# One decoder layer on eight cores: row sums of all units taken from added probabilities, query and key weights loaded in halves, new orders

## What was changed

The four loads that held a query and a key block of 128 columns each (512 KB) become eight of 256 KB, each with its own place to land, semaphore, `loadH` and `loadL`; the masks and some biases are loaded at other points. In units 0, 1, 2, 4, 5 and 6 the probabilities of all four key tiles are added into `P_sum` by GpSimd and VectorE, in unit 3 those of three tiles, and the row sum is one matmul per head on `P_sum` (`P`). In the cross attention, the 64 queries that only the first key tile reaches are summed by a matmul of their own. Unit 7 is as before. The lists of all engines have new orders and banks.

```diff
-ADDED = (0, 1, 2)
+CHAINS = {0: (0, 1, 2, 3), 1: (0, 1, 2, 3), 2: (0, 1, 2, 3), 3: (0, 1, 2), 4: (0, 1, 2, 3), 5: (0, 1, 2, 3), 6: (0, 1, 2, 3)}
...
-LOADS = ([("QK", 0), ("QK", 1), ("V", 0), ("V", 1), ("QK", 2), ("QK", 3), ("KV2", 0), ("O", 0), ("O", 1),
-          ("Q2", 0), ("Q2", 1), ("F", 0), ("F", 1), ("O2", 0), ("O2", 1)] + [("F", i) for i in range(2, CHUNKS)])
+LOADS = ([("WQ", g) for g in range(GROUPS)] + [("WK", g) for g in range(GROUPS)]
+         + [("V", 0), ("V", 1), ("KV2", 0), ("O", 0), ("O", 1), ("Q2", 0), ("Q2", 1), ("F", 0), ("F", 1), ("O2", 0), ("O2", 1)]
...
+         + [("F", i) for i in range(2, CHUNKS)])
 LOAD = {name: n for n, name in enumerate(LOADS)}
...
-FIRST_PLACE = {"QK": 0, "V": 4, "O": 6, "KV2": 8, "Q2": 0, "O2": 2}
+FIRST_PLACE = {"WQ": 0, "WK": 0, "V": 4, "O": 6, "KV2": 8, "Q2": 0, "O2": 2}
...
+def landing_of(name):
+
+    return PLACES + name[1] if name[0] == "WK" else place_of(name)
...
-    xT.0.1@1 warm.17@0 warm.13@2 warm.15@7 xT.0.0@6 xT.0.3@0 xT.0.2@2 Q.0@7 K.0@1 K.1@0 M.0.0@1234 Q.1@5 Q.2@2 M.0.1@1367 V.2@0 V.0@3 turn.0@0
-    S.0.0@4567 V.1@0 M.1.0@7654 S.0.1@0123 K.2@4 M.1.1@7653 V.3@0 M.2.0@1234 turn.1@7 AV.0.0@0 AV.0.1 S.1.0@4567 AV.0.2 AV.0.3 R.0 AV.1.0@1
-    S.1.1@4567 K.4@3 Q.3@2 M.2.1@0456 AV.1.1 AV.1.2 AV.1.3 R.1 K.3@0 warm.18@2 warm.20@3 turn.2@1 S.2.0@4567 M.3.0@0123 warm.19@2 M.3.1@2456
-    AV.2.0@7 AV.2.1 S.2.1@0123 K.6@5 K.5@6 turn.3@4 AV.2.2 S.3.0@0123 AV.2.3 R.2 R.3.0.0@4 R.3.0.1@5 AV.3.0.0 AV.3.0.1 R.3.1.0 S.3.1@0123
-    Wo.0.0.0@7 AV.3.1.0 AV.3.1.1 R.3.1.1 R.3.2.1 AV.3.2.0 R.3.2.0 AV.3.2.1 R.3.3.1 R.3.3.0 AV.3.3.0 AV.3.3.1 Wo.0.0.1 Wo.0.1.0@0 Wo.0.0.2
-    Wo.0.0.3 Wo.0.1.1 Wo.0.1.2 Wo.0.1.3 v2.2@7 v2.1@1 K.7@6 v2.3@0 xT.1.0@2 xT.1.1@5 v2.0@4 Q.4@1 warm.21@0 M.4.0@0234 warm.22@1 M.4.1@7651
...
+    warm.8@2 warm.21@0 warm.15@0 warm.5@6 warm.1@5 warm.10@7 warm.26@4 warm.9@1 warm.3@7 warm.17@5 warm.11@2 warm.13@5 xT.0.1@4 xT.0.0@3 xT.0.2@2 warm.7@6
+    warm.2@0 Q.0@7 xT.0.3@0 Q.1@3 K.0@4 K.1@0 M.0.0@1752 V.0@6 M.0.1@4507 K.2@2 V.1@4 turn.0@5 M.1.0@7610 S.0.0@2345 V.2@0 M.1.1@4375 Q.2@0 S.0.1@1234
+    V.3@5 turn.1@6 M.2.0@2031 S.1.0@4567 AV.0.0@2 AV.0.1 P.0 AV.0.2 AV.0.3 S.1.1@4567 Q.3@1 AV.1.0@3 AV.1.1 AV.1.2 AV.1.3 P.1 M.2.1@1465 K.3@2 K.4@0
+    turn.2@1 S.2.0@4567 M.3.0@3120 warm.20@0 warm.6@7 warm.14@0 M.3.1@0657 S.2.1@1234 AV.2.0@6 AV.2.1 Wo.0.0.0@5 turn.3@7 S.3.0@1234 AV.2.2 AV.2.3 P.2
+    AV.3.0.0@7 S.3.1@0123 Wo.0.0.1 AV.3.0.1@4 AV.3.1.0 AV.3.1.1 AV.3.2.1 AV.3.2.0 AV.3.3.0 R.3.3.0 P.3.0 R.3.3.1 P.3.1 AV.3.3.1 Wo.0.1.0@3 Wo.0.0.2
+    Wo.0.0.3 Wo.0.1.1 Wo.0.1.2 Wo.0.1.3 K.7@5 v2.1@6 v2.2@1 K.6@3 xT.1.0@0 xT.1.1@2 K.5@7 Q.4@1 v2.0@3 M.4.1@4625 M.4.0@7130 Q.7@5 v2.3@6 Q.5@0 turn.4@3
+    S.4.0@4567 warm.18@1 S.4.1@0123 M.5.1@7310 AV.4.0@6 AV.4.1 M.5.0@5342 Q.6@1 P.4 AV.4.2 R.4.0 AV.4.3 M.6.0@7154 turn.5@0 S.5.0@0123 M.6.1@5674
+    S.5.1@0123 AV.5.0@5 AV.5.1 M.7.0@2703 turn.6@1 R.5.0 AV.5.2 AV.5.3 P.5 S.6.0@0123 M.7.1@5764 S.6.1@0123 Wo.1.1.0@5 sum.1.1 turn.7@7 S.7.0@0123
+    AV.6.0@6 AV.6.1 R.6.0 AV.6.2 P.6 AV.7.0.0@7 AV.6.3 S.7.1@1234 AV.7.0.1@0 R.7.1.0 R.7.0.1 AV.7.1.0 R.7.0.0 AV.7.1.1 R.7.1.1 R.7.2.1 R.7.3.1 AV.7.2.1
+    AV.7.3.1 Wo.1.0.0@2 Wo.1.0.1 Wo.1.0.2 Wo.1.0.3 Wo.1.1.1 Wo.1.1.2 Wo.1.1.3 warm.22@4 warm.4@7 warm.16@6 warm.0@4 warm.23@0 warm.27@3 warm.12@2
+    warm.24@5 xT.2.0@1 warm.19@4 xT.2.1@5 warm.25@4 warm.28@3 up.0@37 up.1@24 up.2@6 down.0@10 up.3 down.1 up.4 down.2 up.5 down.3 down.4 up.6 up.7 up.8
+    down.5 down.6 up.9 up.10 down.7 up.11 down.8 down.9 up.12 up.13 down.10 up.14 down.11 up.15 down.12 down.13 down.14 down.15
...
+    stats.1 mv.1 stats.2 mv.2 stats.0 mv.0 norm.1 nmr.2 norm.0 stats.3 mv.3 low.xT.0.1 nmr.3 low.xT.0.0 loadL.4 low.xT.0.3 low.Q.1 low.xT.0.2 loadH.8
+    low.K.0 low.Q.0 loadL.8 loadL.9 max.0.0.2 max.0.0.1 low.K.1 max.0.0.3 max.0.0.0 max.0.1.1 max.0.1.0 max.0.1.3 take.V.0 max.0.1.2 low.K.2 take.V.1
+    max.1.0.3 max.1.0.2 loadL.2 ctxL max.1.0.0 take.V.2 max.1.1.1 max.1.1.0 mask max.1.1.3 max.1.1.2 max.1.0.1 loadH.7 low.Q.2 take.V.3 max.2.0.0 add.0.3
+    max.2.0.3 max.2.0.1 max.2.0.2 flip.0 inv.0 flop.0 divide.0 add.1.2 add.1.3 low.Q.3 max.2.1.3 flip.1 inv.1 max.2.1.0 max.2.1.1 flop.1 max.2.1.2
+    divide.1 low.K.3 low.K.4 max.3.0.3 max.3.0.1 max.3.0.2 max.3.0.0 max.3.1.1 max.3.1.0 max.3.1.2 max.3.1.3 add.2.2 add.2.3 flip.2 inv.2 add.3.1 flop.2
+    divide.2 add.3.2 recip.3.0 divide.3.0 outL.3.0 recip.3.1 divide.3.1 residual.0.0 outL.3.1 stats.4 mv.4 residual.0.1 stats.5 mv.5 norm.4 norm.5
+    low.xT.1.0 low.xT.1.1 low.K.6 low.K.7 low.Q.4 low.K.5 max.4.1.3 max.4.0.2 max.4.1.1 max.4.0.0 max.4.0.3 max.4.0.1 max.4.1.0 max.4.1.2 low.Q.7 loadH.15
+    low.Q.5 add.4.1 add.4.2 max.5.1.1 max.5.1.2 max.5.1.0 max.5.1.3 max.5.0.3 max.5.0.0 max.5.0.2 low.Q.6 max.5.0.1 flip.4 max.6.0.1 inv.4 max.6.0.0
+    max.6.0.2 flop.4 max.6.0.3 divide.4 max.6.1.0 max.6.1.3 max.6.1.2 max.6.1.1 add.5.2 max.7.0.2 max.7.0.3 max.7.0.0 max.7.0.1 flip.5 inv.5 flop.5
+    divide.5 max.7.1.0 max.7.1.2 max.7.1.1 max.7.1.3 add.6.2 loadH.20 loadL.15 flip.6 inv.6 flop.6 divide.6 recip.7.0 divide.7.0 recip.7.1 outL.7.0
...
-    root.1 root.3 root.0 root.2 loadL.2 bo.0 loadL.6 add.0.1 loadL.10 add.0.2 add.1.1 add.1.2 loadL.13 loadL.7 add.2.1 outL.0 add.2.2 outL.1
-    bo.1 loadL.11 loadL.8 outL.2 root.4 root.5 loadL.14 loadL.12 loadL.16 loadL.18 outL.5 outL.4 loadL.15 outL.6 root.6 root.7 loadL.23 loadL.27
-    loadL.28 b2.1 b2.0
...
+    root.1 root.2 root.0 loadL.0 root.3 loadL.1 loadL.5 loadL.6 bo.0 add.0.1 loadL.3 loadL.12 add.0.2 loadL.10 add.1.1 loadL.14 loadL.7 loadL.11 outL.0
+    outL.1 bo.1 loadL.17 add.2.1 loadL.13 outL.2 root.4 root.5 add.4.3 loadL.19 add.5.1 outL.4 add.5.3 add.6.1 loadL.18 add.6.3 outL.5 outL.6 loadL.20
+    root.6 root.7 loadL.16 b2.0 loadL.24 loadL.23 b2.1 loadL.25 loadL.28 loadL.29 loadL.31
...
-    x.1 x.0 x.3 x.2 dma.0 masks dma.1 bias.0 ctx dma.3 dma.4 dma.2 dma.9 dma.6 dma.7 dma.10 dma.8 bias.1 dma.5 dma.12 dma.11 dma.13 dma.16
-    dma.14 dma.17 dma.18 dma.15 dma.19 dma.20 dma.21 bias.2 dma.22 dma.23 dma.24 dma.25 dma.26 dma.27 dma.28
...
+    x.1 x.2 x.0 dma.0 x.3 dma.1 dma.4 dma.5 dma.6 bias.0 dma.7 dma.8 dma.9 dma.12 dma.3 ctx dma.2 bias.1 dma.13 dma.10 dma.11 dma.14 masks dma.17 dma.16
+    bias.2 dma.21 dma.15 dma.18 dma.19 dma.20 dma.22 dma.23 dma.25 dma.24 dma.27 dma.26 dma.28 dma.29 dma.30 dma.31 dma.32
...
+def direct(u, k):
+
+    return k not in CHAINS.get(u, ()) or (k == 0 and layer_of(u) == CROSS)
...
+        def add_probabilities(engine, u, k):
+            chain = CHAINS[u]
+            q0, first = first_query(u, k), k == chain[1]
+            engine.wait_ge(s_done, max(EXPS["exp", u, j] for j in ((chain[0], k) if first else (k,))))
+            if first:
+                older = [v for v in CHAINS if v < u]
+                if older:
+                    wait_weighed(engine, *[item for item in PE_ORDER if item[0] == "P" and item[1] == max(older)])
+            else:
+                wait_added(engine, ("add", u, chain[chain.index(k) - 1]))
+            so_far = PT[:, slot(u, chain[0]), :, q0:SHARE] if first else P_sum[:, :, q0:SHARE]
+            engine.tensor_tensor(P_sum[:, :, q0:SHARE], so_far, PT[:, slot(u, k), :, q0:SHARE],
+                                 ALU.add).then_inc(p_added[ADD_ENGINE["add", u, k]], 1)
...
-            def sum_added(u):
-                bank = BANK["O", u][0]
-                wait_probabilities(u, KT - 1)
-                four_heads(bank, SHARE, SHARE, lambda h: ones[:, :], lambda h: PT[:, slot(u, KT - 1), h, :], False, False)
-                pe.wait_ge(p_added, ADDS["add", u, 2])
-                four_heads(bank, SHARE, SHARE, lambda h: ones[:, :], lambda h: P_sum[:, h, :], False, True).then_inc(weighed, 1)
+                end = SHARE if k not in CHAINS.get(u, ()) else first_query(u, CHAINS[u][1])
+                four_heads(BANK["O", u][0], SHARE + q0, end - q0, lambda h: ones[:, :],
+                           lambda h: PT[:, slot(u, k), h, q0:end], False, closes(("R", u, k))).then_inc(weighed, 1)
+
+            def sum_chain(u, t=None):
+                last = CHAINS[u][-1]
+                wait_added(pe, ("add", u, last))
+                if t is None:
+                    q0 = first_query(u, CHAINS[u][1])
+                    four_heads(BANK["O", u][0], SHARE + q0, SHARE - q0, lambda h: ones[:, :], lambda h: P_sum[:, h, q0:SHARE],
+                               False, closes(("P", u))).then_inc(weighed, 1)
+                    return
+                four_heads(BANK["Tv", u, t][0], P, P, lambda h: ones[:, :], lambda h: P_sum[:, h, t * P:(t + 1) * P],
+                           False, closes(("P", u, t))).then_inc(weighed, 1)
```

More of the change, by code:

```diff
@@ L58, in first_query @@
     return k * P // 2 if layer_of(u) == CROSS else 0
[L62 to L63 removed]
+LOADS = ([("WQ", g) for g in range(GROUPS)] + [("WK", g) for g in range(GROUPS)]
+         + [("V", 0), ("V", 1), ("KV2", 0), ("O", 0), ("O", 1), ("Q2", 0), ("Q2", 1), ("F", 0), ("F", 1), ("O2", 0), ("O2", 1)]
```

(111 more changed lines are left out.)

35 lines of the change are left out of this document (14 added, 21 removed).

## What the kernel has to compute

```python
x = x + self_attention(layernorm(x), wq, bq, wk, bk, wv, bv, wo, bo)   # 16 heads of 32, softmax over 512 keys
x = x + cross_attention(layernorm(x), ctx, Wq, Wkv_expand, Wout)       # 16 heads, causal: query i sees keys 0..i
x = x + gelu(layernorm(x) @ proj1.T + b1) @ proj2.T + b2               # 512 -> 2048 -> 512
```

## Baseline

| | before |
|---|---|
| timed, median of 3 (range) | 191.42 us (191.26 to 191.55) |
| span of the profiled execution | 188.2 us, slowest of 8 cores (183.0 to 188.2) |
| PE busy | 174.1 us (93%) |
| DVE busy | 121.4 us (65%) |
| ACT busy | 76.6 us (41%) |
| POOL busy | 67.8 us (36%) |
| PE's share of the chain that ended last | 79% |
| DMA's share of that chain | 7% |

### Its profile

How to read it: one execution, slowest core, us unless ns; L and a number is a source line. 1 busy time by engine, 2 the same in 40 slices (tenths; PEclk the granted TensorE clock), 3 DMA queues, 4 the chain that set the end, 5 groups by cost and what they waited for, 6 DMA issues and landing times.

```text
span 188.2 us, 4557 instructions; the slowest of 8 cores (183.0 to 188.2 us)
## 1 busy us (share of the span) xinstructions
PE 174.1 (93%) x1924; PEld 138.2 (73%) x1924; DVE 121.4 (65%) x265; ACT 76.6 (41%) x122; POOL 67.8 (36%) x50
## 2 busy tenths in 40 slices
...
GB/s 135 269 304 282 245 308 164 5 0 0 275 63 3 0 5 3 0 14 318 6 203 24 115 5 0 3 3 3 160 118 0 166 180 213 157 71 2 0 0 111
DMA packets 6211, 18.51 MB, mean 98 GB/s; under 512 B 816, under 2 KB 1200, under 8 KB 6192
## 3 DMA queue, kind: packets, MB, share of 16 engines
...
## 4 chain that ended last, share of the span: by engine, by line
PE 79%; DMA 7%; DVE 5%; ACT 3%; issue 3%; POOL 1%; SPq 0%; DVEq 0%; ACTq 0%
PE PS L776 12%; PE PS L629 9%; PE PS L652 8%; PE PS L630 8%; PE PS L631 8%; PE PS L653 8%; PE PS L656 7%; PE PS L760 7%; PE PS L728 5%; DMA W_raw<-weights 4%; DMA x_in<-x 3%; PE PS L769 2%; ACT PT L574 2%; PE PS L645 2%; DVE stats L896 1%
## 5 line engine op out<-in xcount | busy, mean ns | idle before, releaser
L424 POOL TENSOR_TENSOR W<-W_raw,W 128x1024 fp32r<-128x1024 f32 x15 | 36.8, 2465 | 63.2 <-DVE W L918 43.6
L652 PE MATMUL PS<-xTH,W 128*128 128x256 f32 (+1 forms) x112 | 32.8, 317 | 0.9 <-ACT xTH L545 0.8
L574 ACT ACTIVATE PT<-PS 128x1024 f32<-128x1024 f32 (+3 forms) x32 | 25.9, 864 | 15.6 <-PE PS L769 15.6
L653 PE MATMUL PS<-xTH,W 128*128 128x256 f32 (+1 forms) x112 | 32.0, 310 | 0.0
L652 PEld LDWEIGHTS PS<-xTH,W 128*128 128x128 f32 x112 | 22.6, 202 | 5.0 <-issue 2.1
L954 DVE TENSOR_REDUCE m_cols<-PS 128x1 f32<-128x512 f32 x32 | 20.2, 684 | 7.0 <-PE PS L728 6.9
L653 PEld LDWEIGHTS PS<-xTH,W 128*128 128x128 f32 x112 | 22.7, 203 | 1.1
L531 ACT ACTIVATE W<-W_raw 128x1024 fp32r<-128x1024 f32 x18 | 18.3, 1054 | 8.3 <-DMA W_raw<-weights 8.3
L959 DVE CUSTOM_DVE_ANT_0 PS<-PS,mask_qk 128x256 f32<-128x256 f32 (+1 forms) x32 | 16.9, 588 | 5.8 <-PE PS L728 5.8
L656 PE MATMUL PS<-xTL,W 128*128 128x256 f32 (+1 forms) x112 | 20.2, 304 | 0.0
L424 DVE TENSOR_TENSOR W<-W_raw,W 128x1024 fp32r<-128x1024 f32 x14 | 18.6, 1334 | 1.6 <-ACT W L531 1.5
...
## 6 DMA issues: line engine op xcount, KB each, us to landing
...
```

Source lines behind the costliest of these rows:

```text
L424: engine.tensor_tensor(low(name, 0, WIDE), raw(name), high(name, 0, WIDE).bitcast(F32), ALU.subtract).then_inc(wL_ready[LOW_ENGINE[n]], 1)
L574: nc.scalar.activation(PT[:, slot(u, k), :, q0:SHARE], PS[:, b:b + HPG, half + q0:half + SHARE], ACT.Exp, scale=SCALE).then_inc(s_done, 1)
L652: nc.tensor.matmul(dst, high(w, at, P), xTH[:, k, own], start=k == 0, stop=False)
L653: nc.tensor.matmul(dst, low(w, at, P), xTH[:, k, own], start=False, stop=False)
```

## Expected

The prediction took TensorE to set the time: 191.4 us - 4.4 (row sums) - 1.4 (earlier weights) + 2.2 (taken back) = 187.8 us, between 185.0 and 190.8 us.

## Timing with the edit

Change in run time: +5.6%.

The changed kernel takes 202.41 us (201.6 to 205.88) beside 191.26 us for the kernel before on the same chip: 1.056 times as long, with an interval of 1.051 to 1.062. It is 11.1 us slower where 187.8 us had been forecast. Some executions are longer because cores of one die run at a lower clock: the ratios leave them out, and so do the medians that the experiments give for the kernel before.

The account below looks back on a forecast made before the run.

Parts of the forecast that it names:

- 4.4 us of row sums leave it: TensorE's queue in units 0 to 6: fewer row-sum items, 1.4 + 0.9 + 2.1 us, together 4.4 us saved.
- Earlier weights save 1.4 us at the start: At the start, values' weights stand behind about half a megabyte less, near 2 us; 1.4 us of it counted as saved.
- VectorE's additions cost 1.3 us each, 12 us in all, and give back 2.2 us: About eleven additions, some 12 us more for VectorE, mostly off the path; delayed maxima and lost wait filling take 2.2 us back.
- The rival: Additions in one chain over a single buffer delay VectorE's maxima; TensorE waits some 7 us, 192.6 us; chance of slower 0.13.
- A clock dip in the cross attention may go or come, 1.7 us: In the cross attention, a dip like the granted clock of 0.83, worth 1.7 us, may go or come; left to the range.

## Review

### Why the prediction was wrong

The forecast was 187.8 us from 191.4; the kernel took 202.41 us, 1.056 times (1.051 to 1.062) the 191.26 us of the kernel before.

The main cause is that VectorE's new additions, and one normalization, stand still while GpSimd runs a weight pass, and TensorE waits for them. A 1024-wide addition took 3.30 us behind a GpSimd pass of 2.37 us and 1.22 us when that pass had been made to wait. Holding back four of GpSimd's passes in the changed kernel (two of its passes changed places for it), with all work kept, brought it from 199.88 to 193.04 us, 6.8 of the 11.3 us by which it was slower than the 188.62 us of the kernel before on that chip. The Trainium skill, page "SBUF — State Buffer", section "SBUF: two separate sides", has this as an exclusive lock: an operation of VectorE in a 2-port mode, or with two SBUF inputs beside a GpSimd operation that reads SBUF, shares a port pair with GpSimd's; whichever starts first keeps it for the whole instruction, and "the other fully blocks". The traces agree, with the 3.30 and 1.22 us above.

Most of the rest was lost at the start. In the slowest core ScalarE copied the first row maxima at 32.9 us before and at 37.6 and 36.7 us in two profiles of the changed kernel, and with GpSimd's passes held back still at 35.7 us. That part is seen in the traces and was not tried by itself.

Point by point:

- *TensorE bounds the kernel, and 4.4 us of row sums leave it.* The size was about right, and a part of the gain can be seen. With all additions cut to 8 of 256 queries, TensorE of core 2 was busy for 165.1 us instead of 170.5, and the self attention, from the first maxima to the cross attention's first transposed tile, took 51.2 us for the 54.4 us of the kernel before. The other parts took it back: the start 1.0 us, the cross attention, up to the FFN's last transposed tile, 51.0 us for 48.5 (of which 2.1 us is the blocked normalization), the FFN 1.0 us, so that the core took 184.2 us instead of 183.0. The sums removed in the cross attention thus gained nothing; that they had filled time in which TensorE would otherwise wait fits this and was not tested.
- *Earlier weights save 1.4 us at the start.* This step failed too: the start became longer. The idle 1.8 us that the sum rested on were those of the slowest core; core 2 of the same execution was busy for 10.00 of 10 us from 20 to 30 us. Over the eight cores, the first maxima were copied at 31.3 us in the middle (30.7 to 32.9) before, and at 34.4 us (31.5 to 36.7) in the changed kernel's second run. In its slowest core TensorE waited 3.1 us for normalized tiles of x, against 0.3 us in the slowest core before, and its granted clock stood at 0.50 from 10 to 16 us. The halved loads in the old order don't do this (188.89 us beside 188.45, ratio 0.997 to 1.006), which leaves the new orders at the start; they were not tried by themselves.
- *VectorE's additions cost 1.3 us each, 12 us in all, and give back 2.2 us.* This is the main step that failed. The 1.3 us was the mean over 14 passes of which most were not held up (median 1.22 us, longest 2.64 us). In the changed kernel the eleven additions took 19.1 us in the slowest core. The last addition of unit 0 and the last two of unit 2 are released by GpSimd's own addition, which also lets GpSimd start its next pass, and GpSimd was first by about 0.14 us. So the block is built into the order, 2.1 us in each of these units. TensorE waited 5.8 us for VectorE's additions in the slowest core, and behind such a wait its granted clock stood at 0.50 for 3 to 4 us (core 2 when the kernel was run again: near 48 to 51 and 75 to 78 us). The same 16 matmuls took 1.93 us there and 1.05 us where the addition came in time.
- *The rival, that one chain over a single buffer delays VectorE's maxima by 1 us in each of seven units, 192.6 us.* It named the right place and the wrong wait: TensorE waited for the sum itself, three times up to 2.2 us, and the rival counted neither the block nor the clock.
- *A clock dip in the cross attention may go or come, 1.7 us.* In the slowest core it went: from 96 to 146 us its granted clock was 1.00. Dips came at the start and in the self attention instead, for which the sum had no term. One cost lay outside every term: the wait for the FFN's second tile grew to 2.1 us, because a weight pass of GpSimd ran over its normalization (2.56 us for 0.55).

What stays open are the 4.4 us by which the kernel with held passes is still slower than before. The start accounts for most of it in the trace: its slowest core copies the first maxima 2.8 us later than that of the kernel before, and its span is 2.7 us longer. Four of its eight cores run at half clock from about 10 to 14 us, which no core of the kernel before did; these copy the first maxima at 34.9 to 35.7 us and take 190.1 to 190.9 us, the other four at 31.1 to 33.6 us and 184.8 to 188.2 us. The blocked pair in unit 1 (3.56 us for 2.56) is left as well. None of this was tried by itself. With the old row sums under the new orders the kernel took 198.50 us (1.051 times), but there a key weight's pass came late by 2.1 us, so that this doesn't tell orders from sums.
